# The tail of a post-norm decoder layer rewritten: wkv mix without a running maximum, norms applied by ScalarE, FFN bias, residual and split weights inside TensorE products

### Which function is being tuned?

```
def _wkv(w, u, k, v):                      # one channel, k = x, v = ctx_2048
    def step(carry, kv_t):
        p, q, o = carry
        kt, vt = kv_t
        no = jnp.maximum(o, u + kt)
        A = jnp.exp(o - no)
        E = jnp.exp(u + kt - no)
        y = (A * p + E * vt) / (A * q + E)
        no2 = jnp.maximum(w + o, kt)
        A2 = jnp.exp(w + o - no2)
        E2 = jnp.exp(kt - no2)
        return ((A2 * p + E2 * vt, A2 * q + E2, no2), y)
...
def _L0_ffn_ref(x, A, B, W, bias):         # A: 64 x 16 x 512, B: 64 x 512 x 16
    vecs = jnp.einsum('arh,bsh->bsar', A, x)
    arrows = jnp.linalg.norm(vecs, axis=-1)
    _, idx = jax.lax.top_k(arrows, TOPK)   # TOPK = 4
    routes = jax.nn.one_hot(idx, arrows.shape[-1], dtype=x.dtype).sum(-2) / TOPK
    v = jnp.einsum('bsa,bsar->bsr', routes, vecs)
    delta = jnp.einsum('bsa,ajr,bsr->bsj', routes, B, v)
    base = jnp.einsum('bsh,jh->bsj', x, W) + bias
    return base + delta
x = _layernorm(x + attention(x))
x = _layernorm(x + _wkv(w, u, x, ctx_2048))
x = _layernorm(x + _L0_ffn_ref(x, A, B, W, bias))
```

### What does the change do?

The wkv mix takes exponents of the normed x directly; `nw` is max growth per step taken out (0 where w is below 0), added to the exponent as a product of `nw_row` and the times inside the PE transposes. The decay of both scans is one column. Norms are applied by ScalarE as scale and bias, in place in `acc`; the first norm runs five tiles ahead of the rounds instead of all at first. The residual of the wkv stage is added from `acc` by token; that of the FFN is in W, to whose diagonal 1 is added; the bias is a product with a row of ones. A, W and x2 are split into a high and a low fp32r part, and three products replace one fp32 product. A is stored with the rank outermost. The routing mask comes from comparisons with the fourth largest value, and its factor 1/4, twice, goes into the copy of `zT`. The output norm of tile r moves to round r+1.

```diff
+        def by_time(i):
+            pe.wait_ge(on["xn1"], i // KT * NC + NC)
+            pe.wait_ge(on["nw"], 2)
+            pe.wait_ge(on["tpos"], 1)
+            if i:
+                pe.wait_ge(on["E2"], i)
+            for c in range(NC):
+                pe.transpose(banks[0][:, part(c)], t["acc"][:, i // KT, c, part(i % KT)], eye)
+                mm = pe.matmul(banks[0][:, part(c)], lhsT=t["nw_row"][:, part(i % KT)], rhs=t["tpos"][:, part(c)], start=False,
+                               stop=True, skip_group_check=True)
+            mm.then_inc(on["kk"], 1)
...
         def arrows(i):
+            pe.wait_ge(on["x2lo"], i + 1)
+            pe.wait_ge(on["w_lo"], 2 * KT)
             for h in range(2):
-                pe.wait_ge(on["x2T"], i + 1)
                 if i:
                     pe.wait_ge(on["vec"], 2 * (i - 1) + h + 1)
-                for k in range(KT):
-                    mm = pe.matmul(banks[3 + h][:], lhsT=four("x2T", i)[:, k, :], rhs=t["ffn_A"][:, k, h * 512:(h + 1) * 512],
-                                   start=k == 0, stop=k == KT - 1)
+                for n, (k, p, q) in enumerate(TERMS):
+                    mm = pe.matmul(banks[3 + h][:], lhsT=two(f"x2{p}", i)[:, k, :], rhs=t[f"A_{q}"][:, k, h * 512:(h + 1) * 512],
+                                   start=n == 0, stop=n == len(TERMS) - 1)
                 mm.then_inc(on["arrows"], 1)
+        def base(i):
+            pe.wait_ge(on["bias_lo"], 1)
+            if i >= 2:
+                pe.wait_ge(on["yn"], i - 1)
+            for n, (k, p, q) in enumerate(TERMS):
+                pe.matmul(joined(i)[:], lhsT=two(f"x2{p}", i)[:, k, :], rhs=t[f"W_{q}"][:, k, :], start=n == 0, stop=False)
+            for q in ("hi", "lo"):
+                mm = pe.matmul(joined(i)[:], lhsT=t["ones_r"][:], rhs=t[f"bias_{q}"][:], start=False, stop=False)
...
+            if r >= 0:
+                turn_z(r, 0)
             if 0 <= r + 2 < NT:
                 by_token(r + 2)
+            if r + 7 < NT:
+                by_time(r + 7)
             if 0 <= r + 1 < NT:
                 arrows(r + 1)
             if r >= 0:
...
+                turn_z(r, 1)
             if 0 <= r + 2 < NT:
                 norm2(r + 2)
+            if 0 <= r + 1 < NT:
+                base(r + 1)
             if r >= 0:
...
+            act.activation(tokens(i), tokens(i), ACT.Identity, bias=st[:, 11:12], scale=st[:, 9:10]).then_inc(on["xn1"], 1)
...
+            act.activation(by_rank(t["A_hi"][:, k]), by_arrow(t["A_raw"][:, k % 2]).rearrange("p a r -> p r a"),
+                           ACT.Copy).then_inc(on["w_hi"], 1)
+            act.activation(t["W_hi"][:, k], t["W_raw"][:, k % 2], ACT.Copy).then_inc(on["w_hi"], 1)
+        def weights(i):
+            act.wait_ge(on["c"], i + 1)
             if i >= 2:
...
+                act.wait_ge(on["y"], i - 1)
...
+            act.activation(tokens(i), tokens(i), ACT.Identity, bias=sn[:, 11:12], scale=sn[:, 9:10]).then_inc(on["x2"], 1)
...
+            act.activation(two("x2hi", i)[:].rearrange("p k s -> p (k s)"), banks[2][:], ACT.Copy).then_inc(on["x2hi"], 1)
...
+            act.activation(two("yo", i)[:], joined(i)[:], ACT.Identity, bias=sm[:, 11:12], scale=sm[:, 9:10]).then_inc(on["yn"], 1)
...
+        def stats(row, st, sem, i):
+            dve.bn_stats(st[:, 2:8], row).then_inc(on[sem], 1)
+            dve.wait_ge(on[sem], 4 * i + 1)
+            dve.bn_aggr(st[:, 0:2], st[:, 2:8]).then_inc(on[sem], 1)
+            dve.wait_ge(on[sem], 4 * i + 2)
+            dve.tensor_scalar(st[:, 8:9], st[:, 1:2], EPS_LN, None, ALU.add).then_inc(on[sem], 1)
+            dve.tensor_scalar(st[:, 10:11], st[:, 0:1], -1.0, None, ALU.mult).then_inc(on[sem], 1)
...
+            dve.tensor_scalar(t["nw"][:], t["wkv_w"][:], -1.0, 0.0, ALU.mult, ALU.min).then_inc(on["nw"], 1)
+            dve.tensor_scalar(t["nw_row"][:].rearrange("o (k p) -> o k p", k=KT), t["w_row"][:].rearrange("o (p k) -> o k p", k=KT),
+                              -1.0, 0.0, ALU.mult, ALU.min).then_inc(on["nw"], 1)
+            dve.wait_ge(on["nw"], 1)
+            dve.tensor_tensor(t["a"][:], t["wkv_w"][:], t["nw"][:].bitcast(F32), ALU.add).then_inc(on["cols"], 1)
+            dve.scalar_tensor_tensor(out=beta[:], in0=t["nw"][:].bitcast(F32), scalar=-1.0, in1=t["wkv_u"][:], op0=ALU.mult,
+                                     op1=ALU.add).then_inc(on["cols"], 1)
...
+            dve.tensor_tensor(two("ev", i)[:], e[:], t["ctx"][:, i % KT, :], ALU.mult).then_inc(on["ev"], 1)
...
+            dve.tensor_tensor_scan(two("q", i)[:, now], decay, e[:], 0.0, ALU.mult, ALU.add).then_inc(on["q"], 1)
...
+            dve.tensor_tensor_scan(two("p", i)[:, now], decay, two("ev", i)[:], 0.0, ALU.mult, ALU.add).then_inc(on["p"], 1)
...
+            dve.tensor_tensor(e[:], two("r", i)[:], two("q", i)[:, prev], ALU.add).then_inc(on["den"], 1)
...
+            dve.reciprocal(e[:], e[:]).then_inc(on["rden"], 1)
...
+            dve.tensor_tensor(mixed(i)[:], two("num", i)[:], two("e", i)[:], ALU.mult).then_inc(on["y"], 1)
...
+            dve.tensor_tensor(tokens(i), banks[1][:], tokens(i), ALU.add).then_inc(on["res"], 1)
...
+            stats(tokens(i), two("sn", i), "stats2", i)
...
+            dve.tensor_tensor(two("x2lo", i)[:].rearrange("p k s -> p (k s)"), banks[2][:], hi.bitcast(F32),
+                              ALU.subtract).then_inc(on["x2lo"], 1)
...
+            dve.tensor_scalar(pick[:], t["iota"][:], t["idx"][:, TOPK - 1:TOPK], None, ALU.is_le).then_inc(on["pick"], 1)
+            dve.wait_ge(on["pick"], 2 * i + 1)
+            dve.scalar_tensor_tensor(out=pick[:], in0=n2[:], scalar=m8[:, TOPK - 1:TOPK], in1=pick[:], op0=ALU.is_equal,
+                                     op1=ALU.mult).then_inc(on["pick"], 1)
+            dve.wait_ge(on["pick"], 2 * i + 2)
+            if i:
+                dve.wait_ge(on["zz"], i)
+            dve.scalar_tensor_tensor(out=mask[:], in0=n2[:], scalar=m8[:, TOPK - 1:TOPK], in1=pick[:], op0=ALU.is_gt,
+                                     op1=ALU.add).then_inc(on["mask"], 1)
...
+            dve.tensor_tensor(vec, vec, t["mask"][:].unsqueeze(1).broadcast_to([128, NR, NA]), ALU.mult).then_inc(on["chosen"], 1)
...
+            dve.tensor_reduce(t["v"][:], vec, AXX, ALU.add).then_inc(on["v"], 1)
...
+            dve.tensor_tensor(z, t["mask"][:].unsqueeze(2).broadcast_to([128, NA, NR]), t["v"][:].unsqueeze(1).broadcast_to([128, NA, NR]),
+                              ALU.mult).then_inc(on["zz"], 1)
...
+            stats(joined(i)[:], two("sm", i), "stats3", i)
+        dve.wait_ge(on["fills"], 6)
+        norm1(0)
+        norm1(1)
+        columns()
+        for i in range(2, LN1_AHEAD):
             norm1(i)
...
+        clip(0)
         for r in range(-6, NT):
...
+            if r >= 1:
+                norm3(r - 1)
             if 0 <= r + 2 < NT:
                 norm2(r + 2)
             if r + 6 < NT:
...
+                sums(r + 6)
+            if r + 7 < NT:
+                clip(r + 7)
+            if r + 6 < NT:
+                reciprocal(r + 6)
+            if 0 <= r + 2 < NT:
+                turn_x(r + 2)
             if 0 <= r + 1 < NT:
                 choose(r + 1)
+                spread(r + 1)
             if r + 6 < NT:
...
+                quotient(r + 6)
+            if r + 6 + LN1_AHEAD < NT:
+                norm1(r + 6 + LN1_AHEAD)
+        norm3(NT - 1)
...
+        def factor(st, stats, rstd, i):
+            pool.wait_ge(on[stats], 4 * i + 4)
+            pool.tensor_tensor(st[:, 9:10], st[:, 8:9], mhalf, ALU.pow).then_inc(on[rstd], 1)
+            pool.wait_ge(on[rstd], 2 * i + 1)
+            pool.tensor_tensor(st[:, 11:12], st[:, 9:10], st[:, 10:11], ALU.mult).then_inc(on[rstd], 1)
...
+            pool.tensor_tensor(block, block, eye, ALU.add).then_inc(on["diag"], 1)
...
+            pool.tensor_tensor(by_rank(t["A_lo"][:, k]), by_arrow(t["A_raw"][:, k % 2]).rearrange("p a r -> p r a"),
+                               by_rank(t["A_hi"][:, k]).bitcast(F32), ALU.subtract).then_inc(on["w_lo"], 1)
+            pool.wait_ge(on["w_hi"], 2 * k + 2)
+            pool.tensor_tensor(t["W_lo"][:, k], t["W_raw"][:, k % 2], t["W_hi"][:, k].bitcast(F32), ALU.subtract).then_inc(on["w_lo"], 1)
...
+            pool.tensor_tensor(two("num", i)[:], two("r", i)[:], t["ctx"][:, i % KT, :], ALU.mult).then_inc(on["rv"], 1)
...
+            pool.tensor_tensor(num[:], num[:], two("p", i)[:, prev], ALU.add).then_inc(on["num"], 1)
```

More of the change, by code:

```diff
@@ L41 @@
     KS R QS O_state TR Dl De PD O_sum og SD S_first S_next ss f ron on on_turned onT out_proj acc""".split()
[L42 to L47, removed]
+TAIL_SEMS = """d_wkv d_raw0 d_raw1 d_B d_iota d_ctx0 d_ctx1 d_ctx2 d_ctx3 d_out0 d_out1 fills
+    nw ones tpos bias_hi bias_lo cols a diag w_hi w_lo stats1 rstd1 xn1
+    kk E2 c r ev q p den rden rv num y
+    by_token res stats2 rstd2 x2 turned2 x2hi x2lo
+    arrows sq vec n2 m8 i8 idx pick mask chosen v zz
```

(221 more changed lines are left out.)

243 lines of the change are left out of this document (66 added, 177 removed).

### What does the profiler show before the change?

One profiled execution on the slowest core, in us unless ns is written; L12 is line 12 of the kernel. 1 busy time (PEld: TensorE's weight loads), 2 busy tenths in 40 slices (PEclk: granted clock), 3 DMA queues, 4 the chain that ended last, 5 costly groups with the idle time before them and its releaser, 6 DMA issues. The chain is left out here.

```text
span 3460.0 us, 75469 instructions
## 1 busy us (share of the span) xinstructions
PE 3086.6 (89%) x27888; PEld 2332.8 (67%) x27888; DVE 2766.9 (80%) x6451; ACT 1843.4 (53%) x6026; POOL 668.6 (19%) x897
## 2 busy tenths in 40 slices
PE   2799999999999999999999999999999997258888
PEld 0677777777777777777777777777777774123344
DVE  5578888888777878787878787878787875899985
ACT  3455656565655666666656565666566564222221
POOL 0111112121101111111111111212121210555541
PEclk6899999999999999999999999999999998578999
DMA  5333333333333232323232323232333320200000
GB/s 210 126 95 89 96 89 95 88 97 87 92 86 98 82 101 85 100 85 100 85 98 80 103 77 99 76 101 83 97 88 96 90 87 10 86 13 19 18 13 15
DMA packets 398222, 288.44 MB, mean 83 GB/s; under 512 B 230017, under 2 KB 361217, under 8 KB 379905
## 3 DMA queue, kind: packets, MB, share of 16 engines
q1 hardware_dynamic: 397856, 283.62, 27.4%
HBM read 232.84 MB, written 50.73 MB: 82 GB/s over the span
## 5 line engine op out<-in xcount | busy, mean ns | idle before, releaser
L939 DVE SCALAR_TENSOR_TENSOR conv<-xb,convw,conv 128x512 f32<-128x512 f32 x768 | 570.8, 750 | 114.8 <-ACT conv L661 96.5
L474 PE MATMUL bank<-wout,onT 128*128 128x512 f32 x1024 | 510.9, 622 | 22.2 <-issue 22.0
L486 PE MATMUL bank<-x_hi,w_hi 128*128 128x512 f32 x1024 | 431.0, 421 | 18.1 <-POOL w_lo L1005 16.8
L486 PE MATMUL bank<-x_hi,w_lo 128*128 128x512 f32 x1024 | 401.6, 392 | 0.0
L486 PE MATMUL bank<-x_lo,w_hi 128*128 128x512 f32 x1024 | 399.8, 390 | 0.0
L657 ACT ACTIVATE xb<-bank 128x512 f32<-128x512 f32 x256 | 164.4, 642 | 364.5 <-PE bank L486 364.5
L495 PE MATMUL bank<-w_hi,x_hi 128*128 128x256 f32 x1024 | 295.7, 289 | 0.1
L495 PE MATMUL bank<-w_lo,x_hi 128*128 128x256 f32 x1024 | 289.3, 283 | 0.0
L495 PE MATMUL bank<-w_hi,x_lo 128*128 128x256 f32 x1024 | 288.8, 282 | 0.0
L474 PEld LDWEIGHTS bank<-wout,onT 128*128 128x128 f32 x1024 | 175.2, 190 | 165.2 <-issue 154.0
L1000 POOL COPY halo<-xb 128x12 f32<-128x12 f32 x256 | 68.7, 268 | 1116.9 <-ACT xb L657 1116.9
(11 more groups left out here) (206 smaller groups left out, 7258.5 us busy)
## 6 DMA issues: line engine op xcount, KB each, us to landing
x_hi<-x_hi_scratch SPq DMA_DIRECT2D x64, 1024.0 KB, 5.0
x_lo<-x_lo_scratch SPq DMA_DIRECT2D x64, 1024.0 KB, 8.3
decay<-decay_scratch SPq DMA_DIRECT2D x64, 512.0 KB, 5.5
M_scratch<-M SPq DMA_DIRECT2D x128, 256.0 KB, 2.3
w_raw<-in_w_proj SPq DMA_DIRECT2D x64, 384.0 KB, 4.2
Tc<-T_scratch SPq DMA_DIRECT2D x64, 128.0 KB, 2.4
wout<-in_w_out SPq DMA_DIRECT2D x16, 512.0 KB, 3.3
xT<-in_x_chunks SPq DMA_DIRECT2D x1, 4096.0 KB, 12.5
```

Of the source, the lines that this page charges most:

```text
L474: mm = pe.matmul(banks[4 + b][:], lhsT=onT[:, j, b, :], rhs=t["wout"][:, j, :], start=j == 0, stop=j == 1)
L486: mm = pe.matmul(banks[j % 2][:].rearrange("p (b t) -> p b t", b=B), lhsT=t[f"w_{p}"][:, k, j, :], rhs=t[f"x_{q}"][:, k], start=i == 0, st ...
L939: dve.scalar_tensor_tensor(out=y3, in0=xb[:, :, i:i + C], scalar=t["convw"][:, j, i:i + 1], in1=y3, op0=ALU.mult, op1=ALU.add).then_inc(on ...
```

### What were the times without the change?

| | |
|---|---|
| device time, median of 3 | 3462.84 us (3461.65 to 3465.02) |
| profiled execution | 3461.83 us, span 3460.0 us |
| tail: from the first load of `wkv_w` | 2944.4 us |
| first maximum scan (r = -6) | 2976.0 us |
| scans of rounds -5, -4, -3 | one every 16 us |
| round 0 begins | 3080 us |
| last scan (r = 9) | 3320.5 us |
| mean ns of one, VectorE, tail | o scan L1235 1218, o difference L1240 984, L1249 948, denominator L1262 660 and L1265 1642, x2 L1291 787, residual L1328 686, y norm L1338 663, bn_stats 686 to 694 |

### Faster or slower?

| | before | after |
|---|---|---|
| device time, median | 3463.16 us (3461.65 to 3465.02) | 3346.28 us (3343.26 to 3349.02) |
| span of the profiled execution | 3460.0 us | 3346.8 us |

The account below looks back on a forecast made before the run. VectorE was taken to bound the tail's middle at 21 us a round. Round 0 starting near 3045 us, then five rounds of 21, five of 20.2, five of 18 and 17 us of end gave about 3360; predicted 3363 us (3338 to 3400).

Parts of the forecast that it names:

- VectorE's round: Middle of the tail: VectorE's rounds, 26.73 us apart before, get about 10.5 us less and 4.6 more work: 21 us.
- TensorE's round: Middle of the tail: with transposes and new time products 18.5 us, under VectorE's 21, and 17.7 in the late rounds.
- The split products: TensorE's arrows and base: products follow each other at 0.23 us, so arrows 5.5 us for 6.87, base 3.2 for 3.44.
- The time products: New small products on TensorE, counted with the transposes in its round of 18.5 us; the late rounds take 17.7.
- The ramp: Stretch before round 0: an earlier mix and shorter rounds let round 0 start near 3045 us instead of 3080.
- The start of the mix: Beginning of the tail: the first norm for five tiles instead of sixteen starts the mix some 14 us sooner.
- four first wkv rounds: In the ramp before round 0: four rounds of 16 us become 12 each.
- the two rounds in which the FFN fills: Last two rounds before round 0: they lose about 5 us together.
- the shorter start is a saving of its own: Start of the tail: norming five tiles instead of sixteen first was counted as some 14 us gained.
- Middle and end: From round 0 on: five rounds of 21 us, five of 20.2, then five of 18 and 17 us of end.
- The slower way: TensorE, given less work, falls to a clock near 0.57: rounds double to 37 us, about 3620 us; slower 0.03.

### Why was the prediction right?

It forecast 3363 us (3338 to 3400), and 3346.28 was measured. The main cause of the outcome is VectorE's work in the wkv mix and around it: before, it set the rounds of the tail, 26.73 us each (from 3080 to 3326 us it was busy for 230.6 of 246 us, TensorE for 193.2), and the change took some 6.5 us out of each, so that VectorE's rounds fell to 20.2 us; between the first and the tenth FFN product that is 58.3 of the 113.2 us by which the two profiled spans differ, and a part of the ramp's 42.2 comes from it too. Five operations of 128x512 a tile, as many as the change took from the wkv mix, put into VectorE's order again, added 4.2 us net to its round and 64.5 us to the kernel. How the 6.5 us divide among the single parts of the change was not measured. Three steps of the forecast missed.

- **VectorE's round, forecast 21 us: 20.2.** The forecast listed the operations that go and come, each at its duration before. As listed those that go add up to 9.7 us and not to the 10.5 of the forecast, so the list gives 21.7, and 21 is nearer to the measured round by luck. What the list lacks is above all the waiting between VectorE and GpSimd. In a middle round the q scan took 2.29 us before (1.21 in the first four wkv rounds) and 1.22 after, the p scan 1.52 and 1.20, and two waits of VectorE for GpSimd, 1.0 us together, are gone; against that the first sum of the denominator grew from 0.66 to 1.72 us. GpSimd's busy time from 3100 to 3300 us fell from 106.4 to 50.9 us.
- **TensorE's round, forecast 18.5 us and so well under VectorE's: 19.96.** This step failed. The split products were sized rightly from their distance of 0.23 us, not from their shown duration of 0.39: arrows (x2 by A) 5.79 us and base (x2 by W) with bias 3.47, for a forecast of 5.5 and 3.2. The time products between the transposes were mis-sized: together they take 2.0 us a round, where the forecast had 0.8 more than in the late rounds without them. So TensorE became the floor of the rounds, and the miss cost little only because 19.96 is still a shade under 20.2. With one fp32 product again in place of three split ones the kernel took 3372.97 us, 26.7 more, paid in nearly every round; without the reciprocal, 3.3 us of VectorE a tile, it took 3343.22, hardly less.
- **The ramp, forecast 35 us shorter, lost more.** This term was mis-sized, and it holds most of the distance to the measured time: round 0 was forecast to begin near 3045 us, and TensorE began it at 3034.9 (3080.2 before). The start of the mix came 15.4 us sooner after the first load (forecast 14). Its four first wkv rounds took 47.1 us (forecast 48), and the two rounds in which the FFN fills took 32.6 us (forecast 36), so that VectorE began the mix of round 0 at 3038.7. TensorE is now 3.8 us ahead of that; before, the two began level. Up to the first FFN product the ramp is 42.2 us shorter.
- **That the shorter start is a saving of its own** holds in part. With all tiles normed first, the mix began 13.4 us later after the first statistics, yet the tail was only 3.2 us longer in its profile and the median 9.4: in the kernel after, the norm's work has moved into VectorE's rounds, and TensorE once waits for it there, in a round of 24.8 us. Which of 3 and 9 us it is stays open, as the scatter of the part before the tail is as large.
- **Middle and end, forecast 206 us for ten rounds and 107 behind them: 206.8 and 105.1,** from TensorE's first operation of round 0 at 3034.9 us to the end of product 9 at 3241.7 and on to 3346.8. That the ten rounds agree so closely is luck: most were shorter than forecast (19.96 us), but round 0 took 23.8 and the one with TensorE's wait 24.8, which was not in the forecast.
- **The slower way, a granted clock near 0.57 in the FFN,** did not come: 0.98 in the middle. Its price was too high: 18.5 us at 0.57 of the clock are some 32, not the 37 of the forecast.

In the ramp after, VectorE is not alone either. Without the reciprocal it was 5.6 us shorter, without GpSimd's computing of the low halves of A and W 4.1, and with neither 15.6 (one profiled execution each).

### What carries over to other kernels?

When work is taken from the engine that sets a pipelined round, price the round of the next engine with the same care, every small product and transpose in it: the gain ends there, here 0.2 us below the new round. Price matmuls by the distance between their starts, not by the duration that is shown. When an engine's work is removed from a ramp, look which engine stands beside it: removed alone, each of two engines near a balance gives little (here 5.6 and 4.1 us, and 15.6 together).

### What did the runs show of the hardware?

Operations of VectorE with two SBUF inputs and a product of GpSimd did not run side by side here. The kernel after, VectorE and GpSimd:

```profile
3104.16 1.20 DVE L1324 TENSOR_TENSOR_SCAN p<-a,ev 128x512 f32<-128x512 f32 x1
3104.18 2.26 POOL L1453 TENSOR_TENSOR num<-r,ctx 128x512 f32<-128x512 f32 x1
...
3105.28 1.72 DVE L1327 TENSOR_TENSOR e<-r,q 128x512 f32<-128x512 f32 x1
```

GpSimd's product takes 1.26 us alone and 2.26 here: a microsecond more, about the length of the scan (1.20) beside which it starts. VectorE's sum takes 0.67 alone and 1.72 here: it ends about 0.6 us after the product does. The Trainium skill, "SBUF — State Buffer", section "SBUF: two separate sides", states that a VectorE instruction with two SBUF inputs and a GpSimd one that reads SBUF share one pair of ports, which the first to start holds for its whole instruction while the other blocks. By that rule each would stand in line in just this way, and the trace agrees with its 2.26 and 1.72.

Three fp32r products cost less than one of fp32: 3 times 0.23 is 0.69 us, against 0.86 (6.87 us for eight). The Trainium skill, "FP8 and Floating Point Precision", section "TensorE Precision Notes", counts four passes for true fp32. Four times 0.23 would be 0.92, an estimate by that count, near the 0.86 to 0.89 measured.

A short wait can cost more than itself. Between product 4 and product 5 TensorE waited 1.7 us for the last normed tile (three stretches of the kernel after, columns as above):

```profile
3130.00:3140.00 10.00, 10.00 (x33) 5.06 (x31) 9.62 (x19) 1.49 (x3) 0.00 (x0) 1.00 0.00 0
3140.00:3150.00 10.00, 8.29 (x23) 5.88 (x23) 9.83 (x16) 2.94 (x5) 6.87 (x8) 0.66 0.16 52
3150.00:3160.00 10.00, 10.00 (x42) 6.60 (x41) 6.59 (x12) 4.91 (x8) 0.00 (x0) 1.00 0.00 0
```

The granted clock is 1.00 before and behind it and 0.66 in the stretch with the wait, a part of it at the lower of the two levels. The arrows took 7.78 us there instead of 5.79, and the round was 4.8 us longer. With the norm first, neither the wait nor the longer round is there. Three other kernels have a wait at the same place. Without the reciprocal, and without that and the low halves, TensorE waited 0.77 us, the granted clock was 0.83 in the 10 us around it, and the round was 2.5 us longer than 19.96. But without the low halves alone it waited 1.71 us, the clock stayed at 1.00, and the round was only 1.9 us longer:

```profile
3143.35 0.33 PE L1105 MATMUL bank<-eye,acc 128*128 128x128 f32 x1 [1.71 <-ACT acc L1185]
```

So the length of the wait alone does not decide whether the clock falls; what does was not tried.
